# Expert stage with 17 units in tiles of 4, 4, 6, 2, 1 and copies of picked weight blocks; reordered front and boundaries

## What was changed

Stage 3: 17 units in tiles of 4, 4, 6, 2 and 1; the second group has three tiles. For that group the blocks of both experts are gathered in pairs, first that of the tile of 6, then the other expert's. The tile of 6 reads its slot; ScalarE copies the block that the tile of 2 needs, and VectorE that of the tile of 1, from the pair into buffers of their own (`wp2`, `wp1`), at an offset read from a register. Boundary 2 to 3: the stores of the residual are waited for by GpSimd before its second weight gather instead of before the barrier; four units are gathered first instead of two, and the table rows come in another order. Stage 2: the statistics of a chunk are taken by quarters, each behind its accumulation. Boundary 1 to 2: the buffer of x outlives stage 1 and takes the last two Wo blocks and two of the four slices of attention output; the first Wo block is scaled at the end of stage 1; for two slices the last head's output is written straight to its place. Stage 1: Q and F of head 0 run beside V in the front, and the attention pieces of the last heads have new slots.

```diff
-TILES = (4, 4, 8, 2)
-GROUPS = ((0, 1), (2, 3))
+TILES = (4, 4, 6, 2, 1)
+GROUPS = ((0, 1), (2, 3, 4))
...
-        order = []
+        order = [("S", 0), ("S", 1)]
...
+            order += [("V", 0, tb) for tb in range(4 * s, 4 * s + 4)] + [("Q", 0, s), ("F", 0, s)]
+            if s + 2 < NSL:
+                order.append(("S", s + 2))
+        quanta = []
+        slot0 = [0, 0]
+        for h in range(1, NH):
+            if h <= 12:
+                quanta += [("Q", h, s) for s in range(NSL)] + [("F", h, s) for s in range(NSL)]
+                quanta += [("V", (h - 1) // 4 + 1, 4 * ((h - 1) % 4) + s) for s in range(NSL)]
+            else:
+                for s in (0, 2):
+                    quanta += [("Q", h, s), ("Q", h, s + 1), ("F", h, s), ("F", h, s + 1)]
+            slot0.append(len(quanta))
...
+                if h <= 10:
+                    b0 = slot0[h + 1] + 3 * s
+                elif h == 11:
+                    b0 = slot0[12] + 2 * s
+                elif h == 12:
+                    b0 = slot0[12] + 9 + 2 * s
+                else:
+                    b0 = slot0[h] + 6 + 2 * s
...
+        xb = wo_scope.enter_context(nc.sbuf_tensor("xb", [128, NK * T], BF16))
+        wod = wod01 + [xb[:, 8192 * i:8192 * (i + 1)] for i in range(2)]
+        osl01 = [xb[:, 8192 * i:8192 * (i + 1)] for i in (2, 3)]
...
+                g.wait_ge(s_pp, len(tiles))
+                for db in (2, 3):
+                    g.dma_start(out=wod[db], in_=wo[db]).then_inc(s_wo[db], 16)
...
+                stored = [0, 0, 0]
                 for g in range(4 * NH):
+                    if g == 4 * (NH - 1):
+
+                        sy.wait_ge(s_pp, len(tiles))
+                        for s in range(2):
+                            last = 4 * (NH - 2) + s
+                            sy.wait_ge(s_ost[last % 3], 16 * (last // 3 + 1))
+                            for j in range(3):
+                                done = len([k for k in range(s, last, 4) if k % 3 == j])
+                                if done:
+                                    sy.wait_ge(s_ost[j], 16 * len(range(j, last + 1, 3)))
+                            sy.dma_start(out=osl01[s][:, 0:(NH - 1) * 512],
+                                         in_=o_s[s][:, 0:(NH - 1) * 512]).then_inc(s_osl[s], 16)
+                    if g in at_home:
+                        continue
                     sy.wait_ge(s_oe, g + 1)
                     sy.dma_start(out=o_s[g % 4][:, (g // 4) * 512:(g // 4 + 1) * 512],
                                  in_=osb[g % 3][:]).then_inc(s_ost[g % 3], 16)
+                    stored[g % 3] += 1
...
+                v.wait_ge(s_cpl, 32)
+                v.wait_ge(s_wo[0], 16)
+                for k in range(NK):
+                    wk = wod[0][:, k * 512:(k + 1) * 512]
+                    sc = v.tensor_scalar(wk, wk, gwtile[:, k:k + 1], None, ALU.mult)
+                sc.then_inc(s_gw, 1)
...
-                for db in (2, 3):
-                    g.dma_start(out=wod[db][:], in_=wo[db]).then_inc(s_wo[db], 16)
...
-                load_o(0)
                 sy.dma_start(out=gdt[:], in_=grep[0]).then_inc(s_gd, 16)
                 load_x(0)
                 load_x(1)
                 sy.dma_start(out=xt[2][:], in_=grep[1]).then_inc(s_gd, 16)
-                for s in range(1, NSL):
+                for s in range(2, NSL):
...
-                for j in range(3):
-                    sy.wait_ge(s_xst[j], 16 * len(range(j, CH, 3)))
...
-                        xs_ = x1[:, db * 512:(db + 1) * 512]
-                        v.scalar_tensor_tensor(xs_, pw[(4 * i + db) % 6][:], r3t[:, c], xs_,
+                        d = slice(db * 512, (db + 1) * 512)
+                        v.scalar_tensor_tensor(x1[:, d], pw[(4 * i + db) % 6][:], r3t[:, c], x1[:, d],
                                                ALU.mult, ALU.add).then_inc(s_ev3, 1)
-                    v.drain()
-                    for db in range(4):
-                        v.bn_stats(st6[i % 2][:, db * 6:(db + 1) * 6], x1[:, db * 512:(db + 1) * 512])
+                        v.drain()
+                        v.bn_stats(st6[i % 2][:, db * 6:(db + 1) * 6], x1[:, d])
+                        v.scalar_tensor_tensor(junk[:, d], x1[:, d], 1.0, gdt[:, d], ALU.mult, ALU.mult,
+                                               accum_out=sg4[i % 2][:, db:db + 1])
                     v.drain()
                     v.bn_aggr(mv[i % 2][:], st6[i % 2][:]).then_inc(s_bn, 1)
-                    v.scalar_tensor_tensor(junk[:], x1[:], 1.0, gdt[:], ALU.mult, ALU.mult,
-                                           accum_out=sgd[:, c])
+                    v.tensor_reduce(sgd[:, c], sg4[i % 2][:], mybir.AxisListType.X, ALU.add)
...
+                lead = utab[:, NU + 2:NU + 3]
+                v.tensor_scalar(utab[:, NU + 3:NU + 5], utab[:, NU + 3:NU + 5], lead, None, ALU.not_equal)
+                v.tensor_scalar(p0t[:], lead, -1.0, 1.0, ALU.mult, ALU.add)
+                v.drain()
+                v.tensor_scalar(idxw[:, 0:3], utab[:, NU:NU + 3], float(NBLK * 128),
                                 crts[:, 60:61], ALU.mult, ALU.add)
+                v.tensor_scalar(idxw[:, 3:4], p0t[:], float(NBLK * 128),
+                                crts[:, 60:61], ALU.mult, ALU.add)
+                v.tensor_single_scalar(pick[:], utab[:, NU + 3:NU + 5], float(2 * H), ALU.mult)
...
-                    if last:
-                        freed.append((0, n))
+                    if gi == 0 and first:
+                        stream.append((tl, ch * FC + f))
+                    if gi == 0 and last:
+                        freed.append((s_mu, n))
+                    if tl == 2 and last:
+                        stream += [(2, ch * FC + f), (3, ch * FC + f)]
+                        freed += [(s_mu, n), (s_mu, n)]
+                    if tl == 3:
+                        used.append([((s_mg, n), (s_mu, n))])
+                    if tl == 4:
+                        used[-1].append(((s_mg, n), (s_mu, n)))
                 for (db, tl, off, size) in dsteps[gi]:
                     y += size
-                    stream.append((gi, ch, 1, tl, NF + db * 8 + ch))
-                    freed.append((1, y))
+                    if gi == 0:
+                        stream.append((tl, NF + db * 8 + ch))
+                        freed.append((s_my, y))
+                    if tl == 2:
+                        stream += [(2, NF + db * 8 + ch), (3, NF + db * 8 + ch)]
+                        freed += [(s_my, y), (s_my, y)]
+                    if tl == 3:
+                        used.append([((s_my, y), (s_my, y))])
+                    if tl == 4:
+                        used[-1].append(((s_my, y), (s_my, y)))
...
+            wp2 = Ep(nc.sbuf_tensor("wp2", [128, 2 * H], BF16))
+            wp1 = Ep(nc.sbuf_tensor("wp1", [128, 2 * H], BF16))
+            xg = [wp2[:, i * H:(i + 1) * H] for i in range(2)]
...
                 def gather_weights(n):
-                    gi, ch, kind, tl, blkno = stream[n]
+                    at, blkno = stream[n]
                     if n >= NSLOT:
-                        k2, c2 = freed[n - NSLOT]
-                        g.wait_ge(s_mu if k2 == 0 else s_my, c2)
+                        g.wait_ge(*freed[n - NSLOT])
+                    if n >= n_lead + NSLOT:
+                        p = (n - NSLOT - n_lead) // 2
+                        g.wait_ge(s_pk2, 2 * p + 2)
+                        g.wait_ge(s_pk1, 2 * p + 2)
                     g.indirect_dma_start(
-                        out=wsl[n % NSLOT][:], out_offset=None, in_=wall.rearrange("e b p c -> (e b p) c"),
-                        in_offset=bass.IndirectOffsetOnAxis(ap=idxw[:, tl:tl + 1], axis=0),
+                        out=wsl[n % NSLOT], out_offset=None, in_=wall.rearrange("e b p c -> (e b p) c"),
+                        in_offset=bass.IndirectOffsetOnAxis(ap=idxw[:, at:at + 1], axis=0),
                         element_offset=blkno * 128 * 2 * H).then_inc(s_ws[n % NSLOT], 16)
...
-                for u in range(n_a):
+                for u in range(4):
                     table_rows(u)
+                gather_weights(0)
+                table_rows(4)
                 g.wait_ge(s_pcg, 16 * (PD // 128))
-                gather_weights(0)
                 g.wait_ge(s_idx, 1)
-                gather_first(0)
-                gather_first(1)
+                for j in range(4):
+                    gather_first(j)
+                for u in range(5, n_a):
+                    table_rows(u)
+
+                for i in range(3):
+                    g.wait_ge(s_x1[i], 16 * len(range(i, CH, 3)))
+                gather_weights(1)
                 g.wait_ge(s_idx, 2)
-                for j in range(2, n_a):
+                for j in range(4, n_a):
                     gather_first(j)
-                for n in range(1, NSLOT):
+                for n in range(2, NSLOT):
                     gather_weights(n)
```

(78 more changed lines are left out.)

73 lines of the change are left out of this document (44 added, 29 removed).

## The computation

```python
x = L0_attn_x                                   # (8, 2048, 2048), f32
# gated linear attention behind a layer norm, 16 heads of 128
xn = layernorm(x)
q, f, i = xn @ Wq, xn @ Wf, xn @ Wi
q = q * sigmoid(q) * 128 ** -0.5
g = log_sigmoid(f); k = 1 - exp(g)
# per head and token:  h = h * exp(g_t) + k_t v_t^T ;  o_t = q_t h     (v = i)
x = x + (rms_norm(o) * g_weight) @ Wo
# two experts with 8192 hidden features, top-1 routing
xn = layernorm(x)
probs = softmax(xn @ gate_w.T); sel = argmax(probs); top_w = probs[sel]
y_e = (silu(xn @ w_gate[e].T) * (xn @ w_up[e].T)) @ w_down[e].T
x = x + top_w * y_sel
```

## The kernel as it stood

| | |
|---|---|
| runs, us | 4412.42 (median), 4353.2, 4852.11 |
| the profiled execution's own time, us | 4338.45 |
| its span (slowest core) and the fastest core's, us | 4336.8, 4296.8 |
| granted TensorE clock, mean of the cores | 0.974 to 0.980 |
| TensorE busy | 4058.3 us, 94% |
| VectorE, ScalarE, GpSimd busy | 31%, 16%, 12% |
| stage 1, stage 2, stage 3 (about) | 0 to 925, 925 to 1220, 1220 to 4337 us |
| DMA engines' busy share, 1200 to 2800 us and 2800 to 4337 us | 0.91, 0.74 |

### Its profile

The page is one execution under the profiler, slowest core; times in us unless marked ns, Lnnn a source line. Parts: engine busy times, 40 slices in busy tenths (PEclk is TensorE's granted clock), DMA queues, the critical chain, the costliest instruction groups (busy, mean ns, idle before and its releaser), DMA issues.

```text
span 4336.8 us, 54757 instructions; the slowest of 8 cores (4296.8 to 4336.8 us)
## 1 busy us (share of the span) xinstructions
PE 4058.3 (94%) x21168; PEld 1973.3 (46%) x21168; DVE 1338.0 (31%) x2613; ACT 712.3 (16%) x1177; POOL 528.3 (12%) x591
## 2 busy tenths in 40 slices
PE   5999999857939999999999999999999999999997
PEld 2444444423424444444444444555555454545453
DVE  5455555655631221221221211222121213131312
ACT  3354444532310000000000000000000000000000
POOL 1000000000031111111111114111111111111113
PEclk9999999979969999999999999999999999999998
DMA  9113122236779998889888889987777777777775
GB/s 148 31 31 59 31 49 51 52 90 203 169 166 200 177 172 165 166 160 165 165 161 158 151 164 222 215 134 124 119 122 124 123 118 123 124 122 119 124 124 139
DMA packets 96827, 570.31 MB, mean 132 GB/s; under 512 B 13040, under 2 KB 21488, under 8 KB 39168
## 3 DMA queue, kind: packets, MB, share of 16 engines
q0 software_dynamic: 75888, 493.10, 64.6%
q1 hardware_dynamic: 20688, 73.71, 6.1%
HBM read 954.92 MB, written 60.87 MB: 234 GB/s over the span
## 4 chain that ended last, share of the span: by engine, by line
PE 69%; issue 1%; another core or an unknown queue 0%; DMA 0%; POOL 0%; DVE 0%; ACT 0%; POOLq 0%; DVEq 0%; ACTq 0%
PE pg L1157 23%; PE pu L1163 23%; PE py L1181 23%; PE pg L1131 0%; DMA yac<-xln_d,idxt 0%; POOL tabu L941 0%; DVE yac L1113 0%; ACT xs L1058 0%; DVE xs L1093 0%; POOL out_s L987 0%; POOL wsl L966 0%; POOLq L1039 0%; ACTq L1057 0%; DVEq L1109 0%
## 5 line engine op out<-in xcount | busy, mean ns | idle before, releaser
L1157 PE MATMUL pg<-xs,wsl 128*128 128x512 bf16 (+1 forms) x5120 | 1051.1, 358 | 6.3 <-issue 5.2
L1163 PE MATMUL pu<-xs,wsl 128*128 128x512 bf16 (+1 forms) x5120 | 1048.5, 358 | 0.0
L1181 PE MATMUL py<-wsl,hb 128*128 128x512 bf16 x4608 | 1002.8, 380 | 15.9 <-DVE yac L1113 15.9
L1103 DVE TENSOR_TENSOR hb<-tmp,pu 128x512 bf16<-128x512 bf16 x320 | 203.0, 634 | 1783.0 <-PE pu L1163 1756.0
L1157 PEld LDWEIGHTS pg<-xs,wsl 128*128 128x128 bf16 x5120 | 501.2, 98 | 505.1 <-issue 10.3
L1163 PEld LDWEIGHTS pu<-xs,wsl 128*128 128x128 bf16 x5120 | 501.2, 98 | 495.5 <-issue 1.1
L1181 PEld LDWEIGHTS py<-wsl,hb 128*128 128x128 bf16 x4608 | 450.8, 98 | 559.1 <-issue 22.6
L966 POOL DMA_INDIRECT wsl<-wall,idxw x384 | 360.0, 938 | 2537.8 <-PE pu L1163 1708.5
L1113 DVE SCALAR_TENSOR_TENSOR yac<-py,tabu,yac 128x512 f32<-128x512 f32 x576 | 431.3, 751 | 587.3 <-PE py L1181 566.8
L1066 ACT ACTIVATE tmp<-pg 128x512 bf16<-128x512 f32 x320 | 177.4, 554 | 2526.6 <-PE pg L1157 2427.7
L817 PE MATMUL pw<-wod,osl 128*128 128x512 bf16 x1024 | 230.2, 387 | 46.6 <-DMA osl<-o_s 19.9
(11 more groups left out here) (118 smaller groups left out, 1689.5 us busy)
## 6 DMA issues: line engine op xcount, KB each, us to landing
xt<-x_tm SPq DMA_DIRECT2D x16, 1024.0 KB
x_d<-xt SPq DMA_DIRECT2D x16, 1024.0 KB, 13.0
xb<-x_fm POOLq DMA_DIRECT2D x16, 512.0 KB, 46.7
wod<-wi POOLq DMA_DIRECT2D x4, 2048.0 KB, 15.5
wqb<-wq POOLq DMA_DIRECT2D x16, 512.0 KB, 5.6
wfb<-wf POOLq DMA_DIRECT2D x16, 512.0 KB, 8.5
o_s<-osb SPq DMA_DIRECT2D x64, 128.0 KB, 1.8
wod<-wo POOLq DMA_DIRECT2D x4, 2048.0 KB, 23.0
```

Of the source, the lines that this page charges most:

```text
L1103: v.tensor_tensor(hb[:, c0:c0 + w * 128], tmp4[n % 2][:, 0:w * 128], pu[n % 2][:, 0:w * 128], ALU.mult).then_inc(s_hm, 1)
L1157: mm = t.matmul(pg[n % 2][:, 0:w * 128], wt[:, k * 128:(k + 1) * 128], xs_of(k, off, w), start=(k == 0), stop=(k == NK - 1))
L1163: mm = t.matmul(pu[n % 2][:, 0:w * 128], wt[:, H + k * 128:H + (k + 1) * 128], xs_of(k, off, w), start=(k == 0), stop=(k == NK - 1))
L1181: mm = t.matmul(py[y % 4][:], hb[:, h0:h0 + 128], wt[:, c * 512:(c + 1) * 512], start=(c == 0), stop=(c == FC - 1))
```

## On the chip

New time over old: 0.958, so faster.

The changed kernel took 4176.59 us (median of 3 runs, 4158.81 to 4196.68), the kernel before 4412.42 (4353.2 to 4852.11). The ratio is 0.958, with a 95% interval of 0.948 to 0.969: faster. The profiled executions have spans of 4157.3 us after and 4336.8 before.

A forecast was written before the change was run, and what follows sets the result against it. TensorE was taken to bound the expert stage, busy in 94% of the span. Experts about 140, boundaries 45, front and end of attention 10: 195 us off 4353 is 4158, a little more for scatter: 4165 us, range 4110 to 4245.

The forecast's parts named there:

- the removed unit: Expert stage: one 128-token unit of 18 fewer saves TensorE 56 us in down, 86 in gate and up, about 140 together.
- rates by busy time over count: Expert matmuls on TensorE: 512 columns 218 ns (down) or 227 (gate, up), 384 taken as 173, 256 as 119, 128 as 66.
- the copies are hidden: Expert stage: 96 blocks, two halves of about 2.1 us each on ScalarE, as many on VectorE, hidden within 16 us a pair.
- The rival of the prediction: Expert stage: ScalarE's 4.2 us per pair stands in TensorE's path, 400 us come back, 4560 us; slower by over 2%: 0.02.
- the boundaries: Stage boundaries: of 66 us of TensorE waits, early scaling, early loads, output kept on chip and freed gather order return 45 us.
- three waits of TensorE: Stage boundaries: waits for gathered rows, attention output and scaled output weights, 66 us together, most of them to be returned.
- the front and the end of attention: Front of the kernel and end of attention: the change saves 10 us there.

## Afterwards

### Why the time fell, and what the prediction had right and wrong

**The main cause is the removed unit.** TensorE's expert pass, from the first gate matmul to the last down matmul, fell from 3018.5 to 2868.5 us: 150 of the 187 us by which the median spans of the cores differ in the profiled executions. With the 17 units and the copies put alone into the kernel before, the pass took 2872.1 us; with everything but them changed it took 3013.9. Nothing else in the change touches that pass.

**Right: the removed unit is TensorE time, priced by column counts.** The prediction took 141 us: 56 from the down projection (256 matmuls at 218 ns) and 86 from gate and up, where the tile sizes 3, 3, 2, 1 replace 4, 4, 2. Each of its rates by busy time over count held: 384 columns measured 174 ns against 173 assumed, 128 columns 66 against 66, 256 columns 121 against 119. But a group's busy time counts the end of each run of 16 matmuls twice, about 10 ns a matmul, and the change swaps three runs for four. From the start of one run to the start of the next one matmul takes 215.6 ns at 512 columns, 162.5 at 384, 109 at 256 and 56 at 128. By these the unit is worth 103 + 55 = 158 us, and TensorE's busy time in the pass fell by 154 on core 5. The new groups' own busy times, added up, would give 125. So the 141 is near the 150 measured partly because its rates of 173, 119 and 218 ns lie a little below the 174, 121 and 219.5 of the rows after.

The tile of one unit costs 56 ns for each of its matmuls, each with a weight load of its own of 98 ns, and TensorE had no idle time before them. The Trainium skill, in "TensorE: Matmul & The Clock Gate", section "Back-to-back issue gap", gives about 81 ns for sustained 128-column matmuls with their weight loads and about 131 for 512 columns, and N / 2.4 + 2.5 ns for a single matmul's gap. This trace has 56 and 215.6 ns in streams with their loads; the measurement decides, and it stands by the formula (56 and 216) and not by the sustained figures.

**Right: the copies are hidden.** The prediction set about 4.2 us of ScalarE copies against 16 us of a pair of blocks. A copy of 128x2048 took 1.90 us on ScalarE and 0.69 on VectorE. With every copy made twice, 728 us of copies on ScalarE, the pass took 2871.1 us against 2868.5. The rival of the prediction, 400 us given back and 4560 us in all, did not come.

**Wrong: the boundaries, 45 us forecast, 13 to 15 measured** (from the last attention matmul to the first gate matmul, 369.9 us before and 354.8 after on the die with the longer turn into the experts, 345.7 and 332.6 on the other). The step that failed was to take three waits of TensorE, 34.7, 19.9 and 11.6 us, as mostly removable because the change loads, scales and gathers earlier. Behind them stood other waits:

- Between attention and Wo, the waits of 19.9 us (for the attention output) and 11.6 us (for the scaled Wo block) went, and one of 16.9 us at the barrier came. The loads of the last two Wo blocks, 4 MB in f32 each, start at 886 us. SyncE's two loads of attention output, issued 7 us later, land at 925 to 929 us, and the last stores of attention output, which the barrier needs, land just behind them: SyncE waited 14.4 us for them instead of 1.4. With the two Wo loads put back behind the barrier, the stores landed in 1.7 us and TensorE waited 4.2 us there, but then 22.0 us for the blocks. So the early loads are worth 10 to 13 us. The whole stretch from the last attention to the last Wo matmul gave back 15 us (286.7 to 271.8) of the 31 that the two waits promised. The Trainium skill, "DMA: Bandwidth & Descriptors", section "Queues, rings and completion order", says that each DMA engine turns between the queues that have work, and that a semaphore's increment lands only after the earlier writes of that engine, across its queues. The trace agrees in so far as the stores of SyncE were late only when the loads of GpSimd were ahead of them, 1.7 against 14.7 to 16.2 us; whether they waited for those or for SyncE's own loads, which were late with them, no run here separates.
- Between Wo and the experts nothing moved: 43.1 us before, 42.5 after. Taking the residual's stores off the barrier gave nothing: with their wait put back it took 43.0 us. The last scatter into the table holds the barrier, before the change as after it. GpSimd waits for it there, and its first gather starts 2.9 to 3.3 us after that scatter's landing on every core whose landing the trace has, while the residual's last store lands 0.1 to 2.0 us earlier. No run moved the scatter itself.
- From the first transpose to the first gate matmul the die with the shorter turn took longer, 16.3 to 23.1 us, and the other about the same, 38.6 to 37.7. With the reordered gathers but the tiles of before, the shorter turn was 23.0 us too, so the order makes the difference and not the 17 units. The first four units are gathered early, but the others wait for table rows that are now fetched behind them. The timeline of the changed kernel on a core of the die with the longer turn (start us, us, engine line, operation, idle before and its releaser):

```profile
1203.90 0.96 POOL L665 DMA_INDIRECT tab_d<-tokw,posi  x1 [1.22 <-DVE posi L742]
...
1219.04 0.98 POOL L1000 DMA_INDIRECT tabu<-tab_d,idxu  x1 [14.17 <-POOLq L107]
...
1227.21 0.94 POOL L1006 DMA_INDIRECT yac<-xln_d,idxt  x1 [1.08 <-DVEq L1179]
...
1236.13 1.86 PE L1244 MATMUL pg<-identb,yac 128*128 128x128 bf16 x16 [32.68 <-DMA yac<-xln_d,idxt]
...
1243.52 0.94 POOL L1006 DMA_INDIRECT yac<-xln_d,idxt  x1 [6.89 <-DVEq L1179]
...
1250.63 1.01 PE L1244 MATMUL pg<-identb,yac 128*128 128x128 bf16 x8 [1.97 <-DMA yac<-xln_d,idxt]
```

  The first rows are gathered at 1227 us, 8 us after the barrier (in the kernel before it was 11, the same core's 1240.5 to 1251.5), but the fifth unit's gather comes at 1243.5, when the table rows of units 5 to 8 have landed, and TensorE has its rows at 1250.6. The earlier start is given back at the fifth unit. On the die with the longer turn VectorE and ScalarE then stand idle ahead of their copies of transposed rows, here for 9.4, 11.1 and 18.0 us, and the trace names only "remote" as the releaser; the cause stays open.

**Half right: the front and the end of attention, 10 us forecast, 17 measured.** The end of attention gave 6.9, and it did so without the removed unit: 6.8 us with everything else changed. Of the 10.0 at the front most belongs to the removed unit, which the prediction had not counted there: with the units alone changed the last projection matmul came 8.2 us earlier than on the same cores before, with everything else changed only 2.1 us earlier. A unit less halves the padding rows that are filled with zeros at the start of stage 1, and with the units alone changed nothing else differs in that stage. TensorE's first wait for x fell from 33.8 to 28.0 us with the units alone changed (core 5) and went from 34.0 to 34.8 with everything else changed (core 1); the DMA engines' busy share is 0.96 over the first 60 us.

The sum was 195 us. By the median spans it is 187 in the profiled executions: 150 from the pass, 17 from the front and the end of attention, and 19 from the boundaries as the median of all cores' own stretches has it. The miss at the boundaries, 26 to 32 us, was half offset by the pass (9 us more than forecast) and by the front and the end of attention (7 more), so a part of the closeness is luck: the measured median, 4176.59 us, lies 12 above the 4165 predicted.

### What to carry to other kernels

Where TensorE runs without waits, price a removed or re-cut tile by its columns, for each width from a row of the kernel itself, and take the time from the start of one run of matmuls to the start of the next: busy time over count, which counts the ends of runs twice, gave 141 us here for the 150 measured, and start to start gives 158. A wait at a stage boundary is worth what is left when the next one behind it takes over: list what the barrier itself waits for and when each of these lands, and what an earlier load will delay in the DMA engines, before counting a wait as saved. Engines that are mostly idle can pay for a choice of operand by copying, here one of two experts' blocks, as long as the copies of a block fit well into the time that TensorE spends on it.

### What the runs showed of the hardware

- Runs of 16 matmuls with a weight load for each started 3.45 us apart at 512 columns and a granted clock of 1.00, 2.60 at 384, 1.75 at 256 and 0.89 at 128: 56 ns a matmul at 128 columns, although a load is 98 ns long.
- Stores of 128 KB, which land 1.7 us after their issue in the median, landed after 14.7 to 16.2 us when two loads of 4 MB had been issued 27 us before them by another engine and two loads of 1.9 MB 21 us before them by the same one. With the 4 MB loads moved behind them they landed after 1.7 us.
- A ScalarE copy of 128x2048 bf16 at an offset read from a register took 1.90 us, a VectorE copy of the same 0.69 us; with 728 us of such copies on ScalarE and 266 on VectorE beside them, TensorE's matmuls kept their pace (2871.1 us for the pass against 2868.5).
- The time from the first transpose to the first gate matmul has two levels by die: before, 33 to 44 us on cores 0 to 3 and 16 to 17 on cores 4 to 7; after, 23 to 24 on cores 0 to 3 and 36 to 40 on cores 4 to 7. In other executions of kernels with the changed order the dies are the other way round (36 to 43 us on cores 0 to 3 and 22 to 24 on cores 4 to 7). The engines that copy the transposed rows stand idle in the longer turns, and the trace names no instruction that releases them. The cause was not tested.
